# Turning the expert gates earlier and moving two projections behind the first turn in a fused attention and mixture-of-experts block

### Which function is being tuned?

```python
x = x + conv(_ln_c(x))                     # 96 channels, 48 x 48 pixels
t = tokens(x)                              # 2304 tokens of 96
t = t + ffn(_ln_t(t))

def conv(x):                               # qkv, 2x2 max pool, 3x3 depthwise, channel attention
    ...
    out = jax.nn.gelu(out, approximate=False)          # 24 x 24 pixels
    out = jnp.repeat(jnp.repeat(out, 2, axis=2), 2, axis=3)
    return jnp.einsum('bchw,oc->bohw', out, w_proj) + b_proj

def ffn(x):                                # 4 experts, hidden 384
    probs = jax.nn.softmax(x @ gate_w + gate_b)
    masked = probs * top2_mask(probs)
    masked = masked / (masked.sum(-1, keepdims=True) + 1e-09)
    h = jax.nn.gelu(jnp.einsum('bsd,edh->ebsh', x, w1) + b1, approximate=False)
    y = jnp.einsum('ebsh,ehd->ebsd', h, w2) + b2
    return jnp.einsum('bse,ebsd->bsd', masked, y)
```

### What does the change do?

The gates are turned by PE between the two tiles of pair 0 of chunk 1, into bank 4, once four low parts are done, and ACT copies them before that pair's Gelu. The gates of chunk 0 go to a buffer of their own, `gb0` (the memory of `xT`, which is free by then), by two DMAs of two experts each; `gb` starts with chunk 1, whose four rows no longer wait. Before the turn of tile 5, which uses bank 4 too, PE waits for the gate copy. ACT copies one number in four of `go` to `gop` (the memory of `sqj`), and the projections read that copy, behind the turn of the first tile. ACT makes the high part of pair 5 of chunk 0 too, and DVE's cast is gone. The outputs of chunk 0 are spread in another way over the pairs of chunk 1, and the low part of tile 5 is made behind the split of pair 4.

```diff
-HIGH_BY_SCALAR = (0, 1, 2, 3, 4, 5)
-SECOND_CHUNK = {1: ((0, 0), (0, 1)), 2: ((0, 2), (0, 3)), 3: ((1, 0),), 4: ((1, 1),)}
+SECOND_CHUNK = {1: ((0, 0),), 2: ((0, 1), (0, 2)), 3: ((0, 3), (1, 0)), 4: ((1, 1),)}
+LAST_LOW_AT = 4
...
+        gb0 = xT[0:C, 0:E * CH]
+        gop = sqj
...
             sp.wait_ge(gates_out, 16)
-            for c in range(NCH + 1):
+            for i in range(2):
+                sp.dma_start(gb0[:, 2 * i * CH:2 * (i + 1) * CH].rearrange("p (e n) -> p e n", n=CH),
+                             gates[2 * i:2 * i + 2, 0:CH].partition_broadcast(C)).then_inc(gb0_in[i], 16)
+            for c in range(1, NCH + 1):
                 if c < NCH:
                     for e in range(E):
-                        if c:
+                        if c > 1:
                             sp.wait_ge(y_gated, (c - 1) * E + e + 1)
...
+            act.wait_ge(gelu_o, len(GO_PARTS))
+            act.activation(gop[:, :], go[0:C, :].rearrange("p (n f) -> p n f", f=4)[:, :, 0],
+                           ACT.Copy).then_inc(go_packed, 1)
...
-                if high_by_scalar(c, p):
-                    act.wait_ge(l2_done, 2 * (c * NPAIR + p - HB + 1))
-                    act.activation(cols(h_hi, p % HB, 2 * CH).rearrange("p (j n) -> p j n", n=CH), src, ACT.Gelu)
+                act.wait_ge(l2_done, 2 * (c * NPAIR + p - HB + 1))
+                act.activation(cols(h_hi, p % HB, 2 * CH).rearrange("p (j n) -> p j n", n=CH), src, ACT.Gelu)
...
-                act.activation(gateT[:, :], bank(5, NT * E, 128), ACT.Copy).then_inc(gT_copied, 1)
+                act.activation(gateT[:, :], bank(4, NT * E, 128), ACT.Copy).then_inc(gT_copied, 1)
...
                 for p in range(NPAIR):
+                    if is_chunk(c, 1) and p == TURN_GATES_AT:
+                        take_gates()
                     gelu(c, p)
...
-                if not high_by_scalar(c, p):
-                    dve.tensor_copy(hi, h).then_inc(hi_copied, 1)
-                    dve.wait_ge(hi_copied, hi_count(c, p))
...
-                dve.wait_ge(gb_in[e], 16 * c + 16)
+                if is_chunk(c, 0):
+                    dve.wait_ge(gb0_in[e // 2], 16)
+                else:
+                    dve.wait_ge(gb_in[e], 16 * c)
...
-                    if is_chunk(c, 1) and p == TURN_GATES_AT + 2:
-                        low_from_bank(5)
                     if not is_whole(c, p):
                         split(c, p)
+                    if is_chunk(c, 1) and p == LAST_LOW_AT:
+                        low_from_bank(5)
                     for d, e in gated_now(c, p):
                         output(d, e)
...
+                    if c == NCH - 1:
+                        pe.wait_ge(gT_copied, 1)
...
                 pe.matmul(bank(1 + 2 * b, cols=HP), pars[0:C, P_PROJ:P_PROJ + C],
-                          go[0:C, b * 4 * HP:(b + 1) * 4 * HP].rearrange("p (n f) -> p n f", f=4)[:, :, 0],
-                          start=True, stop=True).then_inc(proj_done, 1)
+                          gop[:, b * HP:(b + 1) * HP], start=True, stop=True).then_inc(proj_done, 1)
...
+            turn_back(1, 0)
+            pe.wait_ge(go_packed, 1)
             projection(0)
             projection(1)
-            turn_back(1, 0)
...
                 pe.wait_ge(gate_done, 1)
-                pe.wait_ge(ln[1]["lo"], 5)
-                pe.transpose(bank(5, NT * E, 128), gate[:, :], ident).then_inc(gT_done, 1)
+                pe.wait_ge(ln[1]["lo"], 4)
+                pe.transpose(bank(4, NT * E, 128), gate[:, :], ident).then_inc(gT_done, 1)
...
             def first_product(c, p):
                 for j in (2 * p, 2 * p + 1):
+                    if is_chunk(c, 1) and j == 2 * TURN_GATES_AT + 1:
+                        turn_gates()
...
-                    if is_chunk(c, 1) and p == TURN_GATES_AT:
-                        turn_gates()
```

More of the change, by code:

```diff
@@ L124, in is_whole @@
     return isinstance(c, int) and p in WHOLE.get(c, ())
-def high_by_scalar(c, p):
-    return not is_chunk(c, 0) and p in HIGH_BY_SCALAR
 def pairs_until(c, p):
     return (divmod(n, NPAIR) for n in range(c * NPAIR + p + 1))
[L137 to L142, removed]
 def splits(c, p):
@@ L286, in build @@
         att_ready, attT_done, attT_copied = sem("att_ready"), sem("attT_done"), sem("attT_copied")
+        go_packed = sem("go_packed")
         av_done, gelu_o, proj_done, proj_ready = sem("av_done"), sem("gelu_o"), sem("proj_done"), sem("proj_ready")
@@ L291, in build @@
         l1_done, gelu_done, h_split, l2_done = sem("l1_done"), sem("gelu_done"), sem("h_split"), sem("l2_done")
-        hi_copied = sem("hi_copied")
         gates_out, gb_in = sem("gates_out"), [sem(f"gb_in{e}") for e in range(E)]
+        gb0_in = [sem(f"gb0_in{i}") for i in range(2)]
         y_gated, acc_done = sem("y_gated"), sem("acc_done")
@@ L379, in _ @@
             sp.wait_ge(gates_out, 16)
-            for c in range(NCH + 1):
+            for i in range(2):
+                sp.dma_start(gb0[:, 2 * i * CH:2 * (i + 1) * CH].rearrange("p (e n) -> p e n", n=CH),
+                             gates[2 * i:2 * i + 2, 0:CH].partition_broadcast(C)).then_inc(gb0_in[i], 16)
+            for c in range(1, NCH + 1):
                 if c < NCH:
                     for e in range(E):
-                        if c:
+                        if c > 1:
                             sp.wait_ge(y_gated, (c - 1) * E + e + 1)
                         sp.dma_start(cols(gb, e), gates[e, c * CH:(c + 1) * CH].partition_broadcast(C)).then_inc(gb_in[e], 16)
-                if 0 < c < NCH:
+                if c < NCH:
                     sp.wait_ge(acc_done, c * E)
@@ L590, in chunk @@
                     if is_chunk(c, 1):
-                        if p == TURN_GATES_AT:
-                            take_gates()
                         if p == TURN_GATES_AT + 1:
@@ L866, in output @@
                     dve.wait_ge(y0_done, c * E + e + 1)
-                    dve.tensor_tensor(cols(yg, e), cols(y0, c * E + e), cols(gb, e), ALU.mult).then_inc(y_gated, 1)
+                    dve.tensor_tensor(cols(yg, e), cols(y0, c * E + e), cols(gb0, e), ALU.mult).then_inc(y_gated, 1)
                 else:
@@ L896, in _ @@
             output(NCH - 1, E - 2)
-            dve.wait_ge(gb_in[E - 1], 16 * NCH)
+            dve.wait_ge(gb_in[E - 1], 16 * (NCH - 1))
             dve.wait_ge(acc_done, (NCH - 1) * E)
@@ L1034, in projection @@
             def projection(b):
-                pe.matmul(bank(1 + 2 * b, cols=HP), pars[0:C, P_PROJ:P_PROJ + C],
-                          go[0:C, b * 4 * HP:(b + 1) * 4 * HP].rearrange("p (n f) -> p n f", f=4)[:, :, 0],
+                pe.matmul(bank(1 + 2 * b, cols=HP), pars[0:C, P_PROJ:P_PROJ + C], gop[:, b * HP:(b + 1) * HP],
                           start=True, stop=True).then_inc(proj_done, 1)
+            turn_back(1, 0)
+            pe.wait_ge(go_packed, 1)
             projection(0)
             projection(1)
-            turn_back(1, 0)
             def turn_gates():
                 pe.wait_ge(gate_done, 1)
-                pe.wait_ge(ln[1]["lo"], 5)
-                pe.transpose(bank(5, NT * E, 128), gate[:, :], ident).then_inc(gT_done, 1)
+                pe.wait_ge(ln[1]["lo"], 4)
+                pe.transpose(bank(4, NT * E, 128), gate[:, :], ident).then_inc(gT_done, 1)
             pe.wait_ge(lastrow_set, 2)
```

### What did one profiled run look like?

The page is one execution under the profiler, slowest core; times in us unless marked ns, Lnnn a source line. Parts: engine busy times, 40 slices in busy tenths (PEclk is TensorE's granted clock), DMA queues, the critical chain, the costliest instruction groups (busy, mean ns, idle before and its releaser), DMA issues.

```text
span 139.6 us, 2296 instructions
## 1 busy us (share of the span) xinstructions
PE 131.2 (94%) x727; PEld 110.2 (79%) x727; DVE 107.4 (77%) x289; ACT 81.4 (58%) x139; POOL 53.1 (38%) x55
## 2 busy tenths in 40 slices
PE   6989999999998998999999599999999999999990
PEld 2445555999996966877798499999999999999980
DVE  5798957899777477998965985788697887788723
ACT  2896965322324606687686445786776676686420
POOL 8599596400000000420914594415232222424241
PEclk9999999999999999999999869999999999999999
DMA  4799500000000000000015132122022112111201
GB/s 120 260 207 272 117 0 5 0 2 0 0 5 0 0 0 2 0 0 0 5 41 177 65 125 67 42 85 59 30 82 70 62 41 86 42 42 62 65 2 42
DMA packets 6606, 7.97 MB, mean 57 GB/s; under 512 B 2331, under 2 KB 6147, under 8 KB 6501
## 3 DMA queue, kind: packets, MB, share of 16 engines
q1 hardware_dynamic: 6195, 7.42, 18.6%
q10 hardware_dynamic: 402, 0.44, 1.0%
HBM read 6.94 MB, written 0.92 MB: 56 GB/s over the span
## 4 chain that ended last, share of the span: by engine, by line
PE 73%; ACT 8%; DMA 6%; DVE 5%; issue 4%; POOL 1%; POOLq 1%; ACTq 0%; SPq 0%; DVEq 0%
PE psum L940 14%; PE psum L941 13%; PE psum L942 13%; PE psum L965 9%; PE psum L1101 4%; PE psum L975 3%; PE psum L973 3%; PE psum L978 3%; PE psum L1032 3%; DMA gb<-gates 2%; DMA pars<-par 2%; PE psum L935 2%; ACT diag_hi L463 2%; DMA gates<-gateT 2%; ACT xn_lo L459 2%
## 5 line engine op out<-in xcount | busy, mean ns | idle before, releaser
L647 DVE TENSOR_TENSOR h_lo<-hf,h_hi 128x768 fp32r<-128x768 f32 x29 | 38.1, 1317 | 11.5 <-ACT hf L560 11.5
L447 POOL TENSOR_TENSOR xs<-xs,yg 96x384 f32<-96x384 f32 x23 | 25.6, 1114 | 40.6 <-DVE yg L870 33.8
L559 ACT ACTIVATE h_hi<-psum 128x768 fp32r<-128x768 f32 x28 | 22.7, 812 | 20.0 <-PE psum L942 16.6
L940 PE MATMUL psum<-xn_hi,w_hi 97*128 (+1 forms) x70 | 25.6, 366 | 0.0
L941 PE MATMUL psum<-xn_hi,w_lo 97*128 (+1 forms) x70 | 24.0, 342 | 0.0
L942 PE MATMUL psum<-xn_lo,w_hi 97*128 (+1 forms) x70 | 24.0, 342 | 0.0
L560 ACT ACTIVATE hf<-psum 128x768 f32<-128x768 f32 x29 | 23.3, 804 | 0.5 <-PE psum L942 0.5
L940 PE MATMUL psum<-h_hi,w_hi 128*96 128x384 f32 x58 | 20.0, 344 | 1.8 <-DVE h_lo L647 1.8
L440 POOL TENSOR_TENSOR xs<-xs,pr 96x384 f32<-96x384 f32 x6 | 6.4, 1099 | 37.7 <-DVE gs L693 31.6
L941 PE MATMUL psum<-h_hi,w_lo 128*96 128x384 f32 x58 | 19.8, 342 | 0.0
L942 PE MATMUL psum<-h_lo,w_hi 128*96 128x384 f32 x58 | 19.7, 340 | 0.0
(11 more groups left out here) (166 smaller groups left out, 216.3 us busy)
## 6 DMA issues: line engine op xcount, KB each, us to landing
gb<-gates SPq DMA_DIRECT2D x24, 144.0 KB, 2.7
xs<-x SPq DMA_DIRECT2D x1, 864.0 KB, 9.8
out<-xs SPq DMA_DIRECT2D x5, 144.0 KB, 2.0
w1s<-w SPq DMA_DIRECT2D x1, 576.0 KB
w2s<-w SPq DMA_DIRECT2D x1, 576.0 KB, 6.6
xT<-xt SPq DMA_DIRECT2D x1, 432.0 KB, 4.5
xT<-xt SPq DMA_DIRECT2D x1, 288.0 KB, 3.7
pars<-par ACTq DMA_DIRECT2D x1, 196.5 KB
```

The costliest lines, as they stand in the source:

```text
L447: pool.tensor_tensor(cols(xs, c), cols(xs, c), cols(yg, e), ALU.add).then_inc(acc_done, 1)
L559: act.activation(cols(h_hi, p % HB, 2 * CH).rearrange("p (j n) -> p j n", n=CH), src, ACT.Gelu)
L647: dve.tensor_tensor(lo, h, hi.bitcast(F32), ALU.subtract).then_inc(h_split, 1)
L940: pe.matmul(o, w_hi, m_hi, start=start, stop=False)
```

### How fast was the old version?

| | |
|---|---|
| median of 3 runs | 141.62 us (141.44 to 141.75) |
| profiled execution | 141.43 us, its span 139.6 us |
| PE busy | 131.2 us (94% of the span) |
| DVE busy | 107.4 us (77%) |
| ACT busy | 81.4 us (58%) |
| POOL busy | 53.1 us (38%) |
| chain that ended last | PE 73%, ACT 8%, DMA 6%, DVE 5% |

### What did the forecast say?

From 53 us PE sets the time, except at two waits. Gains of 1.41 (front) and 1.47 (chunk 1) sum to 2.88 us, taking the profiled 141.43 to 138.55 and the median 141.62 to 138.7; range 136.6 to 141.0.

### Did it help?

The edit saved 1.7% of the run time.

The kernel after takes 0.983 of the time before (95% interval 0.980 to 0.986). Its profiled execution took 138.89 us with a span of 137.0 us, where before took 141.43 with 139.6; the forecast from that was 138.55. To read the ratio one has to know that it rests on the 7 of 20 executions (138.7 to 140.2 us, median 139.0) that kept TensorE's full clock throughout, that the other 13 (140.9 to 142.7 us) had it at the lower level for a while, as before had it in 38 of the 39 executions beside the experiments, and that the medians of all 20 are 141.16 us for after and 141.95 us for before.

The account below looks back on a forecast made before the run.

Parts of the forecast that it names:

- Part 1: Front: projections behind the first turn, reading a packed copy, let the opening product start at 52.01, not 53.41: 1.41 us.
- the packed price: Projections on PE: four records reading adjacent numbers take 0.97 us in all instead of 2.03.
- Parts 2 and 3: ACT's last high part and earlier gate turn in chunk 1: PE waits 0.2 us, gates start 1.6 us earlier.
- Part 4: DVE's new order in chunk 1: old wait closes, two new ones of 1.3 and 0.75 us, chunk 2 gains 1.48.
- the old hole: PE's wait in chunk 1 before the change, 76.51 to 78.44, 1.93 us, for the split of pair (1,2); forecast to close.
- the 1.79 of slow products: Products behind PE's 1.93 us wait in chunk 1, at granted clock 0.50; counted within the 3.72 us lost.
- The full price by that page: DVE in chunk 1: if three POOL adds of 1.17 exclude it entirely, 3.5 us hold-up and an estimated 140.6 us.
- an early landing: Chunk 0's gates landing early lets POOL's first add run beside no split and saves some 0.5 us.
- the clock's: Rival: PE's two new waits in chunk 1 count like one, slow stretch costs 1.79 again, 140.5 us; chance 0.30.
- The late pair: Rival: chunk 0's gate pair lands with six rows, at 78.1, chunk 2 begins 2.75 later; 143.0 us; chance 0.07.
- the slow packed read: Rival: packing does not speed the projections, the opening product starts at 53.07, 1.07 less gained; 139.8 us; chance 0.05.
- DVE keeps up: Rival: POOL's adds miss the splits in chunk 1, neither new wait exists, 4.93 us gained, 136.7 us; chance 0.12.

Follow-up runs that it names:

- the front alone: The kernel before with only the packed copy and the projections behind the first turn: 0.983 of the time before (0.975 to 0.990), profiled at 139.66 us.
- the kernel with small adds: The kernel after with POOL adding only four of 384 columns of chunk 0's outputs: 137.88 us in the profile, 138.05 median.
- row by row: The kernel after with chunk 0's gates fetched by four DMAs of one row instead of two of two: 138.99 us median.
- the turn undone: The kernel after with gates turned behind both tiles of pair 0 and copied behind its Gelu: 142.35 us median, 1.002 of the time before.
- the last profile: The kernel after, unchanged, run again: 139.07 us median; the profiled execution took 140.88 us, span 138.8.

### Why was the prediction right?

*Part 1* forecast 1.41 us (53.41 - 52.01 is 1.40); 1.48 was measured, and both experiments on it agree: the front's gain adds to the rest, and the packed price of 0.97 was exact. The ACT copy was mis-sized: 1.24 instead of 0.74. It reads with the stride too. Its cover of 5.06 was wide enough: ACT still sat idle for 2.24 before `xn_hi`.

*Parts 2 and 3* forecast a wait of 0.2 at the gate turn (0.2), the pair's landing 3.7 after its issue (3.91) and a wait of at most 1 us on DVE (1.08, a little over). The gate copy was to come 3.0 earlier in time: 69.03 to 66.10 is 2.93.

*Part 4* forecast that the old hole closes and that PE waits 1.3 for `output(1,0)` and 0.75 for the last low part. Both waits came, with 0.9 and 1.0. On the clock of the trace before, `output(1,0)` was to end at 80.0 and the low part at 81.85; measured are 78.42 + 1.48 = 79.90 and 80.45 + 1.48 = 81.93. That the second is so near is partly luck: the prediction's terms, 80.0, 1.23 and 0.5, add up to 81.73, and the split among them took 1.63 instead of 1.23. The term that was mis-sized in the end is PE's restart. I let chunk 2 begin with the end of the low part, at 81.9, by the row in which PE followed a split within 0.05 us (78.39 to 78.44). Here it followed after 0.33, the "issue" of the chain, and that is most of the difference between 1.12 and the 1.47 of the sum. The sum also counted the 1.79 of slow products as time to be won back; the front alone shows that the full clock by itself wins 0.44 of it, since a wait for `output(1,0)` then stands in their place. The wait for `output(1,0)` ends in 0.14 of issue in the front-alone kernel, the one for the low part in 0.34 in the kernel with small adds as well; that wait stands just ahead of PE's loop, but that the loop makes the difference was not tried.

The size of POOL's hindrance was right (1.5 us up to `output(1,0)`, as 1.84 - 1.12 and 1.36 - 0.56, against 1.6), its place was not: I had put it on the splits, and in the profile of the result it fell on the outputs. For the sum the place did not matter, as the 2.23 us of the two profiles of after show. The Trainium skill, "SBUF — State Buffer", section "Who interferes with whom", says that the order of issue, and not the shape of the operation, decides who blocks. The rows agree that one of the two goes undisturbed while the other is held up (a split of 0.95 and an add of 1.60), and in the kernel with small adds the outputs took 0.5. Who issued first the rows do not show: of two adds that began 0.31 and 0.32 ahead of a split, one held it up and the other did not. The full price by that page in the prediction, 3.5 us, did not come, since POOL waited too, with adds of 1.60 and 2.13 where one by itself took 1.01. One clause fell: an early landing was to save some 0.5, and row by row it saved nothing.

Of the rivals, the clock's did not come in the profile of the result (1.00 from 78 to 82), but it came in the 13 executions that are named with the ratio, so that 0.30 was too little for it. To that extent the forecast was lucky: 138.7 fits the other seven, and the median of all 20, 141.16, lies above the range that was given. What decides stays open. The clock fell behind a wait of 3 us (0.50, the turn undone) and behind two of 1.2 and 0.6 (the last profile); it did not fall behind two of 0.9 and 1.0 in the profile of the result, nor behind 1.7 and 0.9 in that of the front alone, a kernel in which it fell in three of six executions. The late pair (3.91) and the slow packed read (0.97) are refuted by the rows above. "DVE keeps up" was reached only by moving work.

### What carries over to other kernels?

Before you shorten an engine's late line, list who waits for each of its steps in order: the next wait behind the one that you remove limits your gain, and here two such waits took back 1.9 of 3.7 us. A step that needs nothing from a pending transfer (here the last low part) belongs in the gap in which the engine waits for a DMA anyway, not at the end of its line. Where an idle stretch lets the clock fall, compare times at the same granted clock before you put a gain down to the change: here 0.44 of 2.60 us was the clock's. When a bank's user is known at build time in one chunk and a loop register in the next, the wait falls back to the general one, and that may be the last thing that stands in the way.

### What did the runs show of the hardware?

A float32 matmul that reads its moving operand at a stride of 16 bytes took 2.1 times as long as with adjacent numbers (0.507 and 0.242 us a record of 288 columns), both at a granted clock of 1.00. ACT's copy at the same stride took 1.24 us for 576 numbers, where another of its copies, of 676 adjacent numbers, took 0.77 in the trace before; no run read the same 576 without the stride.
